# Channel sums taken off TensorE, and the second bias folded into the residual product

## What was changed

The channel sums leave TensorE's convolution stage. VectorE reduces each convolution bank straight from PSUM to a [112, 64] tile, GpSimd adds these up, and TensorE sums over partitions once per image, together with the squares, now with the data as weights and a single column of ones. VectorE's picking of groups becomes two small products with a selection matrix. The next bank's convolution waits for the reduction (`x1_sum`).

For the second bias, x1 grows from 112 to 128 partitions: sixteen transfers at the start put the bias's rows into partitions 112 to 127 of part 0, and the residual's matrix gets 16 more rows (`irest`). The product `b2U` x `b2v` goes.

```diff
 def conv_bank ... # TensorE's order, in image(b)
-            def channel_sums(kk, first=False, last=False):
-                for part in range(2):
-                    i = mm(PS[:, 0, :], ones16[0:W, :], x1[:, part, :, bass.ds(kk * ROWS, ROWS)], ...)
...
                 for kk in (2, 3):
                     chunk_in(b, kk + 1)
-                    if kk == 2:
-                        pe.wait_ge(S["x1_lo"], b * NCONV + 1)
+                    pe.wait_ge(S["x1_sum"], b * NCONV + kk - 1)
                     conv_bank(kk, kk % 2)
-                    pe.wait_ge(S["x1_lo"], b * NCONV + kk)
-                    channel_sums(kk - 2, first=(kk == 2))
                 def conv(kk, o, t):
+                    pe.wait_ge(S["x1_sum"], b * NCONV + kk - 1)
                     conv_bank(kk, o)
-                    pe.wait_ge(S["x1_lo"], b * NCONV + kk)
-                    channel_sums(kk - 2)
...
                 straight(4, NCONV, conv)
-                channel_sums(NCONV - 2)
                 pe.wait_ge(S["m0_diag"], b + 1)
                 mm(PS[:, 5, 0:C], ones32[0:C, :], m0d[:], start=True, stop=True)
                 pe.wait_ge(S["x1_lo"], (b + 1) * NCONV)
-                channel_sums(NCONV - 1, last=True).then_inc(S["sums_done"], 1)
+                pe.wait_ge(S["x1_sum"], (b + 1) * NCONV - 1)
                 for s in range(4):
                     column_step(u0, 0, s, S1_BANKS[s], 0)
+                column_step(u0, 0, 4, S1_BANKS[0], 4)
                 pe.wait_ge(S["acc_done"], (b + 1) * NCONV)
+                mm(PS[0:C, 1, 0:1], acc_sum[:], ones32[:, 0:1], start=True, stop=True, skip_group_check=True)
                 for r in range(ROWS):
-                    i = mm(PS[:, 1, 0:C], ones32[:], acc[:, r * C:(r + 1) * C], start=(r == 0), stop=(r == ROWS - 1))
-                i.then_inc(S["sumsq_done"], 1)
-                for s in range(4, NS1):
+                    i = mm(PS[0:C, 1, 1:2], acc[:, r * C:(r + 1) * C], ones32[:, 0:1], ...)
+                i.then_inc(S["sums_done"], 1)
+                for s in range(5, 8):
+                    column_step(u0, 0, s, S1_BANKS[s % 4], 4)
+                pe.wait_ge(S["g_chain"], b * G_LINKS + G_SUMS)
+                for p in range(UNITS):
+                    i = mm(PS[:, 1, 8 + 2 * p:10 + 2 * p], k["pick"][:, p * 128:(p + 1) * 128], csum[:], ...)
+                i.then_inc(S["group_sums"], 1)
+                for s in range(8, NS1):
                     column_step(u0, 0, s, S1_BANKS[s % 4], 4)
...
 # VectorE, gn1_steps: next() is called ahead of each of the 16 t_lo
-                dve.wait_ge(S["sums_done"], b + 1)
-                link(lambda: v.tensor_reduce(gst[:, 0, :], PS[:, 0, :].rearrange("p (g n) -> p g n", n=2 * ROWS), AX.X, ALU.add))
-                pick(0, 0)
+                for _ in range(5):
+                    yield
+                dve.wait_ge(S["sums_done"], b + 1)
+                link(lambda: v.tensor_scalar_mul(csum[:], PS[0:C, 1, 0:2], 1.0 / GROUP_N))
                 yield
-                pick(0, 1)
                 yield
+                yield
+                dve.wait_ge(S["group_sums"], b + 1)
+                link(lambda: v.tensor_copy(gcol[:, 0:2, :], PS[:, 1, 8:12].rearrange("p (u i) -> p i u", u=UNITS)))
                 link(lambda: tt(VR, MU, MU, ALU.mult))
-                yield
-                dve.wait_ge(S["sumsq_done"], b + 1)
-                link(lambda: v.tensor_reduce(gst[:, 1, :], PS[:, 1, 0:C].rearrange("p (g c) -> p g c", c=2), AX.X, ALU.add))
-                yield
-                pick(1, 0)
-                pick(1, 1)
...
 # VectorE, conv(b, kk, slot, last)
                 tt(x1[:, 1, :, r], PS[0:W, 6 + slot, :] ..., x1[:, 0, :, r], ALU.subtract).then_inc(S["x1_lo"], 1)
+                if last:
+                    dve.wait_ge(S["sq_done"], (b + 1) * NCONV)
+                v.tensor_reduce(bank_sum[:, slot, :], PS[0:W, 6 + slot, :].rearrange("p (r c) -> p c r", r=ROWS), AX.X, ALU.add)\
+                    .then_inc(S["x1_sum"], 1)
...
 # GpSimd, conv(b, kk, slot, first)
                     pool.wait_ge(S["acc_done"], b * NCONV + kk)
-                    v.tensor_tensor(acc, acc, sq[:, slot, :], ALU.add).then_inc(S["acc_done"], 1)
+                    v.tensor_tensor(acc, acc, sq[:, slot, :], ALU.add)
+                    pool.wait_ge(S["x1_sum"], b * NCONV + kk + 1)
+                    v.tensor_tensor(acc_sum[:], acc_sum[:], bank_sum[:, slot, :], ALU.add).then_inc(S["acc_done"], 1)
...
 # TensorE, cols_residual(u, p, e)
-                mm(PS[0:H, bank, 0:EG * W], b2U[:, p * NE + e, :], k["b2v"][:], start=True, stop=False, ...)
                 for c in range(EG):
-                    for dpart in range(2):
-                        mm(PS[:, bank, 112 * c:112 * c + 112], x1_channel(dpart, p * PC + e * EG + c),
-                           k["icol"][:, 336:448], start=False, stop=False, skip_group_check=True)
+                    ch = p * PC + e * EG + c
+                    mm(PS[:, bank, 112 * c:112 * c + 112], x1w[:, bass.ds(ch * H, LW)], k["irest"][:], start=(c == 0), stop=False, ...)
+                    mm(PS[:, bank, 112 * c:112 * c + 112], x1_channel(1, ch), k["irest"][0:W, :], start=False, stop=False, ...)
...
 # SyncE, at the start
             for q in range(NCH):
                 stack_chunk(0, q)
+            sp.wait_ge(S["bias_lo"], 1)
+            for part in range(4):
+                for c in range(EG):
+                    sp.dma_start(rows[H + 4 * part:H + 4 * part + 4, :, c, :],
+                                 bias_parts[16 * part + 4 * c:16 * part + 4 * c + 4, :, :]).then_inc(S["bias_rows"], 16)
...
 # TensorE, ahead of the first image
-            pe.wait_ge(S["bias_lo"], 1)
+            pe.wait_ge(S["bias_rows"], 16 * 4 * EG)
             pe.wait_ge(S["consts_in"], 16 * len(late_loads))
             pe.wait_ge(S["pads"], 2)
             first_bank(0)
```

More of the change, by code:

```diff
@@ L77, in _constants @@
     g1h = (S5 * G1).astype(np.float16)
-    c["icol"] = np.concatenate([g0h, g0l, g1h, (S5 * S5 * np.eye(H)).astype(np.float16)], 1)
+    c["icol"] = np.concatenate([g0h, g0l, g1h], 1)
     flh = np.zeros((128, H), np.float16)
@@ L90, in _constants @@
     t = [(G0 + G1).T @ e, (G0 + G1).T @ o, G1.T @ e, G1.T @ o]
-    uc, v = np.zeros((64, H), np.float32), np.zeros((64, EG, W), np.float16)
+    uc, rest = np.zeros((64, H), np.float32), np.zeros((128, W), np.float16)
+    rest[0:H] = S5 * S5 * np.eye(H)
     for part in range(4):
[L93 to L98, removed]
+        for q in range(4):
+            for cc in range(EG):
+                uc[16 * part + 4 * cc + q] = S5 * 2 * s * u[q]
+            rest[H + 4 * part + q] = split(S5 * t[q])[part % 2]
+    c["b2u"], c["irest"] = uc, rest
     m1 = np.zeros((2, 2, 2, 2))
@@ L113, in _constants @@
     c["diag"] = (ch[:, None] == np.arange(C)[None]).astype(np.float32)
-    pg = (np.arange(UNITS)[None] * PC + (np.arange(128) % C // 2)[:, None]) // 2
-    c["pick"] = (pg[:, :, None] == np.arange(C // 2)).astype(np.float32).reshape(128, UNITS * C // 2)
+    pg = (np.arange(UNITS)[:, None] * PC + (np.arange(128) % C // 2)[None]) // 2
+    c["pick"] = (np.arange(C)[:, None, None] // 2 == pg[None]).astype(np.float32).reshape(C, UNITS * 128)
     p32 = np.arange(C)[:, None]
@@ L137, in sb @@
             return ctx.enter_context(nc.sbuf_tensor(name, shape, dt))
-        loads = ("colf", "rowf", "lowf", "icol", "ilh", "ihh", "b2u", "b2v", "m1s", "m2s", "selg", "selc", "diag",
+        loads = ("colf", "rowf", "lowf", "icol", "ilh", "ihh", "b2u", "irest", "m1s", "m2s", "selg", "selc", "diag",
                  "pick", "gsel", "half", "b1", "b2", "aw1", "aw2", "cw")
@@ L146, in dynconv_dtcwt_kernel @@
         m2w = sb("m2w", [128, UNITS, 2, 128], fp16)
-        b2U = sb("b2U", [64, C // EG, H], fp16)
-        ones16 = sb("ones16", [128, 128], fp16)
         ones32 = sb("ones32", [W, 128], fp32)
@@ L154, in dynconv_dtcwt_kernel @@
         xs = xsw[:, 0:(H + 2) * WP].rearrange("p (a w) -> p a w", w=WP)
-        x1w = sb("x1", [W, 2 * C * H + SPILL], fp16)
-        x1 = x1w[:, 0:2 * C * H].rearrange("p (a c h) -> p a c h", a=2, c=C)
+        x1w = sb("x1", [128, 2 * C * H + SPILL], fp16)
+        x1 = x1w[0:W, 0:2 * C * H].rearrange("p (a c h) -> p a c h", a=2, c=C)
         T = sb("T", [H, 2, 2, W // 2, PC, 2], fp16)
@@ L175, in dynconv_dtcwt_kernel @@
         Iw = sb("I", [W, 2, 4 * EG * H + SPILL], fp16)
+        bias_parts = Iw[0:64, 0, 0:4 * EG * H].rearrange("p (g h) -> p g h", h=H)
         I = Iw[:, :, 0:4 * EG * H].rearrange("p s (a c l h) -> p s a c l h", a=2, c=EG, l=2)
@@ L183, in dynconv_dtcwt_kernel @@
         gcol = sb("gcol", [128, 8, UNITS], fp32)
-        junk = sb("junk", [128, C // 2], fp32)
+        bank_sum = sb("bank_sum", [W, 2, C], fp32)
+        acc_sum = sb("acc_sum", [W, C], fp32)
+        csum = sb("csum", [C, 2], fp32)
         crow = sb("crow", [128, C], fp32)
@@ L197, in dynconv_dtcwt_kernel @@
```

(79 more changed lines are left out.)

## The program it belongs to

```python
def _gn(v, G=32, eps=1e-5):
    g = v.reshape(B_, G, C_ // G, H_, W_)
    m = jnp.mean(g, axis=(2, 3, 4), keepdims=True)
    s = jnp.var(g, axis=(2, 3, 4), keepdims=True)
    return ((g - m) / jnp.sqrt(s + eps)).reshape(v.shape)
...
    r2 = mult(r1, w2[0]) - mult(i1, w2[1]) + b2[0]
    i2 = mult(r1, w2[1]) + mult(i1, w2[0]) + b2[1]
...
x = x + _L0_conv_ref(_gn(x), L0_conv_conv_w, L0_conv_att_w1, L0_conv_att_w2)
x = x + _L1_conv_ref(_gn(x), L1_conv_w1, L1_conv_w2, L1_conv_b1, L1_conv_b2)
```

## Where the time went without the edit

| | |
|---|---|
| median of three runs | 4071.04 us |
| the profiled execution's own time | 4074.83 us |
| its span, first to last instruction | 4073.0 us |
| TensorE matmul busy | 3786.0 us, 93% |
| VectorE busy | 2530.2 us, 62% |
| ScalarE busy | 2056.0 us, 50% |
| GpSimd busy | 1506.0 us, 37% |
| granted TensorE clock, mean | 0.996 of full speed |
| ScalarE copy of a convolution bank (L651), square of it (L657) | 585 ns, 0.60 us |

### Profiler output for the unedited kernel

One profiled execution on the slowest core, in us unless ns is written; L12 is line 12 of the kernel. 1 busy time (PEld: TensorE's weight loads), 2 busy tenths in 40 slices (PEclk: granted clock), 3 DMA queues, 4 the chain that ended last, 5 costly groups with the idle time before them and its releaser, 6 DMA issues.

```text
span 4073.0 us, 152984 instructions
## 1 busy us (share of the span) xinstructions
PE 3786.0 (93%) x63236; PEld 3284.2 (81%) x63236; DVE 2530.2 (62%) x4308; ACT 2056.0 (50%) x3740; POOL 1506.0 (37%) x1193
## 2 busy tenths in 40 slices
PE   5999999999999999999999999999999999999999
PEld 5788797887878779787887878878788787887877
DVE  4765747657476564766747567475674756747476
ACT  2554636546265463645636456363553635536355
POOL 3433424344243442434325344252432424334243
PEclk9999999999999999999999999999999999999999
DMA  4121221212212122120222202222031220312212
GB/s 121 26 72 45 55 73 32 72 34 55 73 36 73 29 55 77 50 59 25 57 75 54 59 20 66 66 54 64 18 76 53 55 64 23 75 49 55 68 29 71
DMA packets 197314, 225.24 MB, mean 55 GB/s; under 512 B 135184, under 2 KB 166816, under 8 KB 196512
## 3 DMA queue, kind: packets, MB, share of 16 engines
q1 hardware_dynamic: 196640, 215.51, 20.6%
HBM read 108.49 MB, written 51.38 MB: 39 GB/s over the span
## 4 chain that ended last, share of the span: by engine, by line
issue 45%; POOL 26%; PE 24%; DVE 2%; POOLq 1%; ACT 1%; SPq 0%; DMA 0%; DVEq 0%
POOL R L1153 11%; POOL Y L1145 6%; PE PS L458 6%; PE PS L481 4%; POOL TL L1172 4%; PE PS L348 3%; POOL RP L1163 3%; PE PS L444 2%; PE PS L471 2%; PE PS L453 2%; PE PS L467 1%; ACT rt L676 1%; DVE R L785 1%; PE PS L422 1%; PE PS L366 1%
## 5 line engine op out<-in xcount | busy, mean ns | idle before, releaser
L348 PEld LDWEIGHTS PS<-w,xs 128*128 128x128 f16 x13500 | 934.1, 98 | 75.3 <-issue 24.2
L348 PE MATMUL PS<-w,xs 128*128 128x192 f16 (+2 forms) x13500 | 944.6, 231 | 29.3 <-issue 13.0
L1153 POOL TENSOR_TENSOR R<-rt,R 128x672 f16<-128x672 f32 x416 | 607.3, 1460 | 695.1 <-DVE R L949 695.1
L785 DVE TENSOR_TENSOR Y<-PS,Y 128x256 f32 (+3 forms) x896 | 457.2, 552 | 205.5 <-ACT Y L684 204.3
L676 ACT ACTIVATE rt<-PS,b1s 128x448 f32<-128x448 f32 (+1 forms) x896 | 435.9, 539 | 204.5 <-POOL R L1153 171.8
L651 ACT CAST x<-PS 112x512 f32 (+1 forms) x224 | 131.1, 585 | 805.2 <-PE PS L348 805.2
L785 DVE TENSOR_TENSOR x<-PS,x 112x512 f32 (+1 forms) x224 | 154.7, 691 | 604.2 <-ACT Y L657 557.6
L1157 POOL TENSOR_TENSOR xring<-xc,xring 128x896 f16<-128x896 f32 x112 | 204.8, 1828 | 847.9 <-ACT xring L707 847.9
L1145 POOL TENSOR_TENSOR Y<-Y 112x512 f32<-112x512 f32 x208 | 263.8, 1268 | 637.7 <-ACT Y L657 637.7
L401 PE MATMUL PS<-Z,m1w 64*128 64x336 f16 x5376 | 466.3, 305 | 19.6 <-ACT rt L676 17.8
L942 DVE SCALAR_TENSOR_TENSOR Z<-PS,scol,Z 128x672 f16<-128x672 f32 x448 | 407.6, 913 | 102.5 <-ACT Z L668 98.6
(11 more groups left out here) (125 smaller groups left out, 7140.6 us busy)
## 6 DMA issues: line engine op xcount, KB each, us to landing
xc<-in_x SPq DMA_DIRECT2D x448, 224.0 KB, 3.5
xs<-xring SPq DMA_DIRECT2D x476, 114.0 KB, 2.5
out<-O SPq DMA_DIRECT2D x256, 196.0 KB, 2.5
Y<-in_x SPq DMA_DIRECT2D x14, 224.0 KB, 5.5
k_cw<-in_cw SPq DMA_DIRECT2D x1, 1152.0 KB, 5.2
xc<-in_m1raw SPq DMA_DIRECT2D x1, 256.0 KB, 2.6
rt<-in_m2raw SPq DMA_DIRECT2D x1, 128.0 KB, 2.5
k_m1s<-in_m1s SPq DMA_DIRECT2D x1, 128.0 KB, 2.6
```

Of the source, the lines that this page charges most:

```text
L348: i = mm(PS[:, 6 + slot, lo * C:(hi + 1) * C], xsw[:, bass.ds((kk * ROWS + row) * WP + dx, LW)], w16[:, part, w0:w0 + (hi - lo + 1) * C], ...
L785: return v.tensor_tensor(o, a, b_, op)
L1153: v.tensor_tensor(bands(slot, 1), rt[:, :, :, :], bands(slot, 0), ALU.subtract).then_inc(S["r_lo"], 1)
```

## On the chip

Change in run time: -3.2%.

The kernel takes 3941.18 us after the change (median, 3938.09 to 3943.07) against 4073.8 us before in the same comparison: a ratio of 0.9675, 95% interval 0.9662 to 0.9687. 132.6 us went.

What follows compares the result with a forecast made beforehand. TensorE, busy 93% of the span, was taken to bound the convolution and inverse stages, so work leaving it is gained whole. The terms 4071 - 48 - 82 - 5 + 8 gave 3944, stated as 3948 us, range 3925 to 3980 us.

Steps and rivals of the forecast that it cites:

- Channel sums, 82 us: TensorE's convolution stage: removing twelve pairs of channel-sum matmuls an image, 0.426 us each, over 16 images gives back 82 us.
- The bias product, 48 us: TensorE's inverse stage: dropping the 256 bias matmuls, about 188 ns each, gives back 48 us.
- The new reduction, hidden: VectorE, convolution banks: about 0.69 us; a bank's work of 2.6 us stays inside the other bank's 4 us convolution.
- The column stage, 5 us saved: After an image's last bank: first column eviction starts as now; fewer small links save perhaps 0.3 us an image, 5 us.
- The start, 8 us lost: First convolution waits for last chunk, sixteen transfers and their landing, some 13 us; partly covered by existing waits, 8 us lost.
- The way to the other side: Statistics' hand-offs and late loads stretch eviction to 4.6 us; twelve banks stall 0.7 us, costing 134 us, about 4080; slower: 0.04.

## Afterwards

### Why the prediction came out right, and which terms were wrong

The forecast was 3948 us within 3925 to 3980; 3941.2 us was measured. The main cause is the one it named: work left TensorE's stream, which nothing else held up. Eleven pairs of channel sums an image, 0.436 us a pair, gave back 77 us, and the bias products 79 us; with the bias changed alone the kernel took 4012.1 us, with the sums changed alone and VectorE's code as well placed as in the full change 4001.0 us, and those two gains (59.7 and 70.6 us, net of what each lost elsewhere) add up to the 132.6 us of both within 3 us. But the sum held because errors cancelled: the bias gave 31 us more than forecast, and the channel sums, the start, a wait not counted and the column stage took back 5, 10, 6 and 7. That the total came out within 7 us is in good part luck.

- **Channel sums, 82 us: right in kind, one pair too many.** The forecast counted twelve pairs of 0.426 us an image and left out the last two, which stand where TensorE waits anyway. A pair took 0.436 us, but the last three stood behind the last bank: 4.84 us an image, 77 us.
- **The bias product, 48 us: mis-sized, 79 us measured.** The forecast priced it by its 448 columns, 188 ns. It cost 0.41 us, as the period of an inverse step showed (4.94 us with it, 4.53 without). With its operands filled up to 128 rows the step took 4.70 us and the old kernel 4025.3 us in place of 4071.6; with 128 columns but 64 rows it took 4063.9. So the columns' price was right, and the 64 rows cost another 0.23 us: with 64 rows the next weight load begins 0.20 us late, with 128 rows it begins while the product runs. The product's own record, 0.39 us long, hid this: the forecast took what it has above 188 ns for passage through the array. The Trainium skill, page "TensorE: Matmul & The Clock Gate", section "Step-by-step: what each phase is for", says that weight loads are pulled ahead of running matmuls when row groups don't conflict or when the load goes to the background weight buffer; the trace has loads that run ahead behind 128 rows and a hole behind 64, but the 112 rows of the next load overlap the product's rows in both cases, so no run here shows why 64 rows hold it back. The same passage says that the row count doesn't matter for the load's timing; for the length of a load the trace agrees (128 columns took 92 ns with 64 rows and 98 ns with 128), and it is the start of the next load that differs. Of 16 products an image the first of each unit of 32 channels, and the second of the second unit, gave next to nothing, since the step's length there stayed as it was.
- **The new reduction, hidden: right for twelve banks, wrong for the first.** It takes 0.69 us as forecast, and behind the third bank's start TensorE waits for no reduction. But at the head of an image VectorE comes out of its loop's jump late, and the third bank now waits for the first one's reduction: in the second image 1.23 us where it had been 0.62, on the mean 0.36 us more. 6 us, not counted.
- **The column stage, 5 us saved: wrong, about 2 us lost.** The forecast counted on fewer small VectorE instructions between the column evictions. The last eviction ends 12.93 us after the last subtraction, before 12.82: VectorE waits 0.94 us for ScalarE, which waits 1.20 us for a column step behind TensorE's new sums. The forecast counted VectorE's links and not those waits.
- **The start, 8 us lost: mis-sized, 18 us.** It named the right wait, but put sixteen transfers and their landing with the last chunk at 13 us of delay; their issue alone takes 11.5 us, and the first convolution began 24.6 us later. With the transfers spread between the chunks and TensorE waiting for them only ahead of the first residual, the kernel took 3926.5 us: 14.7 us came back.
- **The way to the other side** was a late eviction that holds up the next bank in twelve banks of every image, 134 us. In the change it did not happen. A late eviction did cost much in a part of it, at one bank and through another cause: with the sums alone, and one instruction fewer in VectorE's set-up, VectorE stood for two pieces of 2.8 us at each jump of its loop instead of one, TensorE waited 3.8 to 5.1 us at the third bank in 12 of the 16 images, and 60 of the 71 us were gone (4060.9 against 4001.0 us).

### What to carry to other kernels

Price a product by the period of the loop around it with and without it, not by its columns: here a 64-row product among 112- and 128-row ones cost 0.41 us, and zero rows up to 128 brought it to 0.17. Count, too, which of several equal pieces stand where the engine waits anyway: three of 14 did, not two. Before you believe that one half of a change is worth little, look at the instruction queue's packets and at the idle time with no releaser ahead of a loop's first instruction: a part-change moves the code too, and here one instruction moved 60 us. Small transfers that something waits for at the start go between other transfers, with the wait at their first use, and not behind them all: sixteen of 14 KB took 11.5 us to issue, and doing both gave back 14.7 us.

### What the runs showed of the hardware that was not expected

- The jump back in VectorE's loop costs 2.7 us a turn (40.1 us over 15 turns before the change) even in the good case, and 5.7 us (85.0 over 15) when the code lies badly; 15 more instruction packets go with it. The Trainium skill, page "Runtime: NRT & Kernel Launch", section "Instruction fetch mechanics", says that a taken branch whose target isn't in the instruction memory's window forces a fetch before execution can go on; the trace agrees in that VectorE stands at the head of its loop, 2.8 to 3.0 us a piece. That the bad case is a second fetch in sequence is read from the two equal pieces and the packets; where the blocks' borders lie was not measured.
- A wait of TensorE can cost more than its length: in the second turn with the sums alone TensorE was busy 0.70 of 4.60 us, the granted clock then was 0.57 on the mean over 4 us, between its two levels of 1.2 and 2.4 GHz, and twelve banks took 1.65 us longer (49.70 against 48.05).
- A weight load of 128 columns took 92 ns with 64 rows and 98 ns with 128; one of 112 columns and 64 rows took 122 ns.
